# Rewriting the low-rank expert stage of a vision kernel: images interleaved, hidden rows on the partitions, gate product with an identity block, tokens normalised on GpSimd

**Profiler page.** How to read it: one execution, slowest core, us unless ns; L and a number is a source line. 1 busy time by engine, 2 the same in 40 slices (tenths; PEclk the granted TensorE clock), 3 DMA queues, 4 the chain that set the end, 5 groups by cost and what they waited for, 6 DMA issues and landing times. The chain is left out here.

```text
span 6691.7 us, 128834 instructions
## 1 busy us (share of the span) xinstructions
PE 5796.7 (87%) x44140; PEld 3230.3 (48%) x44140; DVE 3550.5 (53%) x5261; ACT 2484.9 (37%) x3334; POOL 2461.4 (37%) x2361
## 2 busy tenths in 40 slices
PE   8579999999978976668677879999999997889996
PEld 6553333333353344447565653333333335878885
DVE  4247777777746964434544446666666663441212
ACT  2225555555522212223222225555555552112221
POOL 0046556555513951110000045555555541053023
PEclk9789999999988987778757989999999998979998
DMA  4853344434324220000001453333333335667665
GB/s 147 257 178 88 92 95 92 93 92 93 89 66 138 89 59 9 0 1 1 1 0 31 116 175 106 105 107 106 108 106 106 107 99 198 195 233 237 209 225 186
DMA packets 839802, 741.85 MB, mean 111 GB/s; under 512 B 514933, under 2 KB 722454, under 8 KB 828727
## 3 DMA queue, kind: packets, MB, share of 16 engines
q1 hardware_dynamic: 827062, 710.76, 36.3%
q0 software_dynamic: 12288, 25.18, 1.1%
HBM read 463.94 MB, written 278.00 MB: 111 GB/s over the span
## 5 line engine op out<-in xcount | busy, mean ns | idle before, releaser
L1186 DVE TENSOR_REDUCE L3B_nmax<-L3B_R 128x1 bf16<-128x1024 f32 x768 | 941.1, 1227 | 635.0 <-PE L3B_R L1080 635.0
L1186 DVE TENSOR_REDUCE L0B_nmax<-L0B_R 128x1 bf16<-128x1024 f32 x768 | 937.3, 1223 | 390.5 <-PE L0B_R L1080 375.6
L1172 ACT ACTIVATE L0B_PT<-L0B_R 128x1024 f32<-128x1024 f32 x768 | 785.2, 1023 | 671.4 <-PE L0B_R L1090 642.3
L1172 ACT ACTIVATE L3B_PT<-L3B_R 128x1024 f32<-128x1024 f32 x768 | 753.5, 1022 | 575.7 <-PE L3B_R L1090 575.4
L1090 PE MATMUL L0B_R<-L0B_QS,L0B_KS 64*128 64x512 bf16 (+1 forms) x6144 | 806.4, 383 | 42.5 <-issue 36.1
L1116 PE MATMUL L3B_O<-L3B_PT,L3B_VA 128*64 128x512 f32 x3072 | 743.7, 605 | 0.0
L1090 PE MATMUL L3B_R<-L3B_QS,L3B_KS 64*128 64x512 bf16 (+1 forms) x6144 | 730.7, 377 | 2.8 <-DVE L3B_nmax L1186 2.8
L1090 PEld LDWEIGHTS L0B_R<-L0B_QS,L0B_KS 64*128 64x128 bf16 (+1 forms) x6144 | 261.2, 95 | 510.1 <-issue 210.6
L1090 PEld LDWEIGHTS L3B_R<-L3B_QS,L3B_KS 64*128 64x128 bf16 (+1 forms) x6144 | 299.6, 94 | 329.3 <-ACT L3B_PT L1172 5.7
L1111 PE MATMUL L0B_O<-L0B_PT,L0B_VA 128*32 128x256 f32 x6144 | 420.7, 391 | 2.5 <-issue 2.2
L1116 PEld LDWEIGHTS L3B_O<-L3B_PT,L3B_VA 128*64 128x64 f32 x3072 | 186.5, 136 | 371.1 <-issue 371.1
(11 more groups left out here) (406 smaller groups left out, 9182.6 us busy)
## 6 DMA issues: line engine op xcount, KB each, us to landing
L3F_weights<-in_L3F_w SPq DMA_DIRECT2D x79, 1251.0 KB, 5.8
scr_sumsL<-L3B_OT SPq DMA_DIRECT2D x96, 512.0 KB
L3C_sums<-scr_sumsL SPq DMA_DIRECT2D x96, 512.0 KB, 9.7
scr_rel<-L0R_terms SPq DMA_DIRECT2D x64, 384.0 KB
L0B_raw<-scr_rel SPq DMA_DIRECT2D x192, 128.0 KB
L3B_raw<-scr_rel SPq DMA_DIRECT2D x384, 64.0 KB
...
```

What stands on the lines that cost most here:

```text
L1172: nc.scalar.activation(PT[:, (8 * u + j) % NPT, :, :], score_pair(u, j), ACT.Exp).then_inc(s_exp, 1)
L1186: nc.vector.tensor_reduce(nmax[:, u % 2, 4 * t:4 * t + 1], pair.rearrange("p j n -> p (j n)"), AX, ALU.max, negate=True).then_inc(s_mx, 1)
```

**Timings so far.**

| | us |
|---|---|
| median of three timed runs | 6689.68 |
| the three runs | 6679.41, 6689.68, 6699.53 |
| span of the profiled execution | 6691.7 |
| in it, `L2F`: first load issued | 3335.65 |
| in it, `L2F`: last add begins | 3594.22 |

**Reference program.**

```python
h = gelu(einsum('bnd,rd->bnr', x, Wd))            # x: layer-normed tokens; exact gelu
t = h[:, 5:, :]                                   # first five tokens bypass the experts
scores = softmax(einsum('bnr,er->bne', t, Wg))
topk_w, topk_idx = top_k(scores, 1)
expert_all = einsum('bnr,esr->bnes', t, We) + be
combine = sum(take_along_axis(expert_all, topk_idx) * topk_w)
full = concatenate([h[:, :5], t + combine])
return einsum('bnr,dr->bnd', full, Wu) * gamma    # added to the residual
```

**Change tried.** The stage is written anew, for all images in straight-line code.

- **POOL** now normalises the tokens (`tok`). Statistics are taken three images ahead, one `bn_stats` between every two steps of the gate on DVE; `mv` and `rstd` have two copies.
- **PE** transposes into two banks of their own (`turned`), and ACT alone copies them out. The rank-16 product has `wd` as the weights and 512 tokens moving; the two halves of the image land on partitions 0 to 15 and 32 to 47 of one bank `H`. Gelu writes straight to `hT`, so the transposes of `hs` and their copies go.
- The gate product has 84 moving columns: the 16 new ones are an identity, so that it also returns `h` by token. Its two halves read partitions 0 to 31 and 32 to 63. DVE reads `L` in PSUM where it read `LS`.
- `full` is transposed by a plain matmul against the identity, the halves on partitions 0 to 31 and 32 to 63 of `FT`; ACT alone copies it. The last products fill two banks `outs` with two tiles each, and DVE adds two tiles at a time.
- **Order on PE** for each b: gate product of b, transposes of b+1, last products of b-1, rank-16 product of b+1, transposes of `full` of b.

```diff
-        ring = st.ps("ring", [P, 4, 512])
+        turned = st.ps("turned", [CG, 2, 512])
+        H = st.ps("H", [2 * RP, 512])
+        FT = st.ps("FT", [2 * RP, 512])
         L = st.ps("L", [P, 2, 512])
-        HT = st.ps("HT", [P, 2, 512])
-        filled = st.sem("bank_filled")
-        emptied = [st.sem("bank_emptied_scalar"), st.sem("bank_emptied_vector")]
-        norm = Norm(st, "ln", LN_EPS, X, cst["ident"], cst["gavg"], J, lambda n: ring[:, n, :], filled, emptied, early=True)
...
+        outs = st.ps("outs", [P, 2, 512])
+        tok = st.sb("tok", [P, T, C])
+        xnT = st.sb("xnT", [CG, G, HW])
...
+        mv = [st.sb(f"mv{i}", [P, T, 2]) for i in range(2)]
+        rstd = [st.sb(f"rstd{i}", [P, T]) for i in range(2)]
+        wd, wg = st.sb("wd", [CG, G, R]), st.sb("wg", [2 * RP, W])
...
+            for dst, src in ((wd[:, :, :], w["Wd"].rearrange("(k c) n -> c k n", k=G)), (wg[0:RP, :], w["Wge"]), (wg[RP:2 * RP, :], w["Wge"]),
+                             (wu[0:RP, :], w["Wu"]), (wu[RP:2 * RP, :], w["Wu"]),
+                             (gamma[:, :], w["gamma"].broadcast_to([2 * RP, C])), (rank[:, :], cst["rank"][:, 6 - NE:6]),
                              (routed[:, :], cst["routed"])):
                 sp.dma_start(dst, src).then_inc(s_w, 16)
...
+        @block.gpsimd
+        def _(pool):
+            for b in range(B):
+                pool.wait_ge(s_rs, b + 1)
+                pos(pool, s_tn, 4 * b)
...
+                for t in range(T):
+                    i = nc.gpsimd.tensor_scalar(tok[:, t, :], X[:, b * T + t, :], mv[b % 2][:, t, 0:1], rstd[b % 2][:, t:t + 1],
+                                                ALU.subtract, ALU.mult)
+                i.then_inc(s_tok, 1)
...
         def _(pe):
-            pe.wait_ge(s_w, 96)
-            pe.wait_ge(s_pre, 1)
-            with pe.Fori(0, B) as b:
-                pe.wait_ge(s_add, T * b)
-                norm.pe(nc, pe, b)
-                for t in range(T):
-                    for k in range(G):
-                        mm = nc.tensor.matmul(L[:, 0, t * R:(t + 1) * R], norm.xnT[:, k, t * P:(t + 1) * P], wd[:, k, :],
+            def turn(b):
+                pe.wait_ge(s_tok, b + 1)
+                for k in range(G):
+                    for half in range(2):
+                        pos(pe, s_tc, 4 * b + 2 * k + half - 1)
+                        for q in range(4):
+                            mm = nc.tensor.transpose(turned[:, half, q * P:(q + 1) * P], tok[:, 4 * half + q, k * CG:(k + 1) * CG],
+                                                     cst["ident"][:, :])
+                        mm.then_inc(s_tn, 1)
+            def hidden(b):
+                pos(pe, s_g, 2 * b)
+                for k in range(G):
+                    pe.wait_ge(s_tc, 4 * b + 2 * k + 2)
+                    for f in range(2):
+                        mm = nc.tensor.matmul(H[RP * f:RP * f + R, :], wd[:, k, :], xnT[:, k, f * 512:(f + 1) * 512],
                                               start=(k == 0), stop=(k == 1))
                 mm.then_inc(s_h, 1)
-                pe.wait_ge(s_g, b + 1)
-                for t in range(T):
-                    mm = nc.tensor.transpose(HT[0:RP, t // 4, t % 4 * P:(t % 4 + 1) * P], hs[:, t, :], cst["ident"][:, :])
-                mm.then_inc(s_ht, 1)
-                for e in range(2):
-                    pe.wait_ge(s_htc[e], 2 * b + 1)
-                for t in range(T):
-                    mm = nc.tensor.matmul(L[:, t // 4, t % 4 * LW:(t % 4 + 1) * LW], hT[:, t * P:(t + 1) * P], wg[:, :],
-                                          start=True, stop=True)
+            def logits(b):
+                pe.wait_ge(s_g, 2 * b + 2)
+                pos(pe, s_f, b)
+                for q in range(4):
+                    for f in range(2):
+                        mm = nc.tensor.matmul(L[:, f, q * W:(q + 1) * W], hT[RP * f:RP * f + RP, q * P:(q + 1) * P],
+                                              wg[RP * f:RP * f + RP, :], start=True, stop=True)
                 mm.then_inc(s_l, 1)
+            def turn_full(b):
                 pe.wait_ge(s_f, b + 1)
-                for t in range(T):
-                    mm = nc.tensor.transpose(HT[0:RP, t // 4, t % 4 * P:(t % 4 + 1) * P], full[:, t, :], cst["ident"][:, :])
-                mm.then_inc(s_ht, 1)
-                for e in range(2):
-                    pe.wait_ge(s_htc[e], 2 * b + 2)
-                for t in range(T):
-                    if t >= 4:
-                        pe.wait_ge(s_add, T * b + t - 3)
-                    nc.tensor.matmul(ring[:, t % 4, 0:C], fT[:, t * P:(t + 1) * P], wu[:, :], start=True, stop=True).then_inc(s_o, 1)
+                pos(pe, s_fc, b)
+                for q in range(4):
+                    for f in range(2):
+                        mm = nc.tensor.matmul(FT[RP * f:RP * f + RP, q * P:(q + 1) * P], full[:, 4 * f + q, :], cst["ident"][:, :],
+                                              start=True, stop=True)
+                mm.then_inc(s_ft, 1)
+            def products(b):
+                pe.wait_ge(s_fc, b + 1)
+                for j in range(2):
+                    pos(pe, s_add, 4 * b + 2 * j)
+                    for q in range(2):
+                        for f in range(2):
+                            mm = nc.tensor.matmul(outs[:, f, q * C:(q + 1) * C], fT[RP * f:RP * f + RP, (2 * j + q) * P:(2 * j + q + 1) * P],
+                                                  wu[RP * f:RP * f + RP, :], start=True, stop=True)
+                            if q == 1:
+                                mm.then_inc(s_o, 1)
+            pe.wait_ge(s_w, 128)
+            pe.wait_ge(s_pre, 1)
+            turn(0)
+            hidden(0)
+            for b in range(B):
+                logits(b)
+                if b + 1 < B:
+                    turn(b + 1)
+                if b > 0:
+                    products(b - 1)
+                if b + 1 < B:
+                    hidden(b + 1)
+                turn_full(b)
+            products(B - 1)
...
+            def std(b):
+                act.wait_ge(s_var, b + 1)
+                nc.scalar.activation(rstd[b % 2][:, :], rstd[b % 2][:, :], ACT.Sqrt).then_inc(s_std, 1)
+            def turned_copies(b):
+                for k in range(G):
+                    for half in range(2):
+                        act.wait_ge(s_tn, 4 * b + 2 * k + half + 1)
+                        if k == 0 and half == 0:
+                            pos(act, s_h, b)
+                        nc.scalar.copy(xnT[:, k, half * 512:(half + 1) * 512], turned[:, half, :]).then_inc(s_tc, 1)
+            def gelu(b):
                 act.wait_ge(s_h, b + 1)
...
+                pos(act, s_l, b)
+                for f in range(2):
+                    nc.scalar.activation(hT[RP * f:RP * f + R, :], H[RP * f:RP * f + R, :], ACT.Gelu).then_inc(s_g, 1)
+            for b in range(3):
+                if b == 2:
+                    turned_copies(0)
+                    act.wait_ge(s_pre, 1)
+                    gelu(0)
+                std(b)
+            for b in range(B):
                 act.wait_ge(s_sh, b + 1)
                 nc.scalar.activation(e_[:, :, :], e_[:, :, :], ACT.Exp).then_inc(s_e, 1)
...
+                if b + 1 < B:
+                    turned_copies(b + 1)
+                    gelu(b + 1)
+                if b + 3 < B:
+                    std(b + 3)
+                act.wait_ge(s_ft, b + 1)
+                pos(act, s_o, 4 * b)
+                nc.scalar.copy(fT[:, :], FT[:, :]).then_inc(s_fc, 1)
...
-            norm.dve_stats(nc, dve, 0)
-            norm.dve_tok(nc, dve, 0)
...
+            def tile_stats(b, t):
+                if b < B:
+                    V.bn_stats(st6[:, t, :], X[:, b * T + t, :]).then_inc(s_bn, 1)
+            def mean_var(b):
+                if b < B:
+                    pos(dve, s_tok, b - 1)
+                    dve.wait_ge(s_bn, T * (b + 1))
+                    for t in range(T):
+                        i = V.bn_aggr(mv[b % 2][:, t, :], st6[:, t, :])
+                    i.then_inc(s_mv, 1)
...
+            def inverse(b):
+                if b < B:
+                    dve.wait_ge(s_std, b + 1)
+                    V.reciprocal(rstd[b % 2][:, :], rstd[b % 2][:, :]).then_inc(s_rs, 1)
+            def add(b):
+                for n in range(4):
+                    f, j = n % 2, n // 2
+                    t = 4 * f + 2 * j
+                    dve.wait_ge(s_o, 4 * b + n + 1)
+                    xt = X[:, b * T + t:b * T + t + 2, :]
+                    V.tensor_tensor(xt, xt, outs[:, f, 0:2 * C].rearrange("p (t c) -> p t c", t=2), ALU.add).then_inc(s_add, 1)
+            def image(b):
+                def done(n):
+                    dve.wait_ge(s_ch, STEPS * b + n)
...
                 dve.wait_ge(s_l, b + 1)
+                V.tensor_reduce(split(mx[:, :]), lo, AX, ALU.max).then_inc(s_ch, 1)
+                tile_stats(b + 3, 0)
+                done(1)
```

(40 more changed lines are left out.)

131 lines of the change are left out of this document (58 added, 73 removed).

**After the run.** Faster: a run takes 1.6% less time than it did.

The changed kernel takes 6586.75 us (median of 4 runs, 6572.72 to 6597.88), the kernel before 6684.99 (6679.41 to 6699.53). The ratio is 0.9842, with a 95% interval of 0.9817 to 0.9868. So it is 98 us faster where 132 were forecast (6558 from a median of 6689.68): sign and range held, and the gain was a quarter smaller. The profiled execution has a span of 6596.1 us, against 6691.7.

A forecast was written before the change was run, and what follows sets the result against it. The stage was taken as a chain of eight images 30.6 us apart, engines waiting for each other. Fill, image 0, six images at 14.0 less 2, and tail end it 131.9 us earlier: 6558 us, range 6543 to 6590.

The forecast's parts named there:

- the column groups pair: On PE, the rank-16 product's eight records run side by side: 1.9 or 3.6 us; unpaired 3.5 or 7.
- the chain at 1.2 GHz: From image to image over PE's products, the gate on DVE and two adds: 15.8 us.
- fill, to the logits of image 0: Stage start, from 3340.6: statistics, POOL 4.4, transposes, copy, rank-16 product, Gelu, gate product; logits at 3358.1.
- tail: Stage end, after the six images: remaining gate, adds, products, transposes and copy, from 3449.0 to 3462.7.
- The mixed clock: Middle images: PE partly at 1.2, partly at 2.4 GHz, so 14.0 us per image, between 15.8 and 12.5.
- The slow sum, 15.8: Middle images with every step at 1.2 GHz: 15.8 us each; all six add 11 us (6569).
- The POOL operation: One normalising tensor_scalar of 192 columns on POOL: 0.55 us, eight per image, 4.4 us.
- Gelu's table load in the fill: ACT before image 0: Gelu counted at 1.1 us, table loads of 1.28 taken as hidden.
- no pairing: Rival: PE's groups do not run side by side, rounds double, 6610 us; chance 0.07.
- POOL as the pace: Rival: single `tok` makes POOL set the period, 19.5 us at 2.0 per operation, 6608 us; chance 0.08.
- the dear operation: Rival: all 64 POOL operations on the path, at 4.0 us each slower than before, 6741 us; chance 0.03.
- A gain given back outside: Rival: stages around lose part of the gain, total 6600 to 6660 us; chance 0.03.

The follow-up runs named there:

- order: Changed kernel with PE's rank-16 product of the next image put ahead of the last products of the image before: stage 125.9 us, ratio 0.9837.
- warm: Changed kernel with four superfluous products of 512 columns per image while PE would wait for the adds: stage 137.0 us, ratio 0.9828.
- the second measurement: Changed kernel, unchanged, timed and profiled again against the kernel before: median 6579.82 us, ratio 0.9837.
- one_group: Changed kernel with both halves of every product on the same row or column group, output not the reference's: stage 170.1 us, ratio 0.987.
- pool_twice: Changed kernel with POOL doing each normalisation twice, once into a spare tile: stage 185.6 us, ratio 0.9916.

**Why the forecast held, and where it was too large.**

Its mechanism was right in the points by which it could be read. PE idles behind the first half of the last products, ended by an add, 2.35 to 2.41 us in the image shown above; in three of the six images from 1 to 6 it is 1.10, since PE came last there, in two of them by 0.2 us or less. So the path over the gate and the one over PE's own work and its waits for copies are nearly of one length, which the forecast did not say. Eight records of the rank-16 product in 3.60 at clock 0.50 and 1.90 at 1.00: the column groups pair. `order` moved the rank-16 product off that chain and took 10 us away.

The terms of the chain at 1.2 GHz, forecast and measured from start to start in the image above:

| term | forecast | measured |
|---|---|---|
| half of the last products | 1.45 | 1.58 |
| rank-16 product | 3.55 | 3.39 |
| transposes of `full` | 1.9 | 1.85 |
| gate product, hand-over | 2.0 | 2.05 |
| gate to `full` | 5.95 | 5.52 |
| two adds | 0.95 | 1.06 |
| sum | 15.8 | 15.45 |

The stage by its parts, bounded by DVE's first maximum of an image (3370.85, 3379.69 and 3469.26):

| part | forecast | measured |
|---|---|---|
| fill, to the logits of image 0 | 17.5 | 23.4 |
| image 0 | 10.9 | 8.8 |
| six images | 80.0 | 89.6 |
| tail | 13.7 | 14.7 |
| stage | 122.1 | 136.5 |

Three steps failed, and all of them are sizes.

*The mixed clock, "and take 14.0".* The five images without a wait for POOL took 71.7 us where 5 x 14.0 less 4 made it 66. Both ends of the mix were right: 15.45 at the lower clock, and 12.2 to 12.6 in `warm` at the upper. The middle was a guess that the new stretches of work would bring the clock up halfway. The profile of before had already shown 0.50 with PE busy 2.50 of 2.50 us, which spoke against a clock that rises with the work. The slow sum, 15.8, would have given 75 for the five, nearer but 3 too long. The step costs 6 us.

*The POOL operation, "I take 0.55".* It is 0.99 us, beside 0.30 on VectorE (2.40 for eight). The upper bound of the prediction, two operations at the rate of an add with two streams, 1.0, was the right size. Whether the second operation is what costs was not tried. The price shows where nothing covers it, in the timeline of the kernel after (POOL's first image, and the transposes of images 0 and 2):

```profile
3351.53 7.95 POOL L2279 TENSOR_SCALAR L2F_tok<-X,L2F_mv,L2F_rstd 128x192 f32<-128x192 f32 x8 [37.16 <-DVE L2F_rstd L2419]
...
3359.62 3.67 PE L2291 MATMUL L2F_turned<-ident,L2F_tok 128*96 128x128 f32 x16 [18.89 <-POOL L2F_tok L2279]
...
3383.35 3.70 PE L2291 MATMUL L2F_turned<-ident,L2F_tok 128*96 128x128 f32 x16 [3.71 <-POOL L2F_tok L2279]
```

The fill pays 8 x 0.44, 3.5 us. Then PE waits 3.71 in image 1 for `tok` of image 2, since the image before took only 9.7 us and POOL needs 11.4 from one set of transposes to the next. With this the step costs some 7 us, the largest. The Trainium skill (GPSIMD Engine Reference, section 4.1) calls GpSimd roughly line-rate with one input; the run does not bear that out for this operation, at five ns a column, while its advice to use VectorE for elementwise work held in the fill.

*Gelu's table load in the fill.* The prediction counted 1.1 for Gelu and hid every load. ACT started this one only when `H` was there (timeline of the kernel after):

```profile
3366.25 1.28 ACT L2366 ACT_TABLE_LOAD   x1 [2.34 <-PE L2F_H L2300]
3367.55 1.20 ACT L2366 ACTIVATE L2F_hT<-L2F_H 16x512 f32<-16x512 f32 x2
```

That is 1.28 us on the path. In the middle images the load comes ahead of the wait (at 3417.63, for a Gelu at 3425.42) and is hidden as forecast. Why it comes late in the fill was not tried.

What made up for some of it was luck with the clock: image 0 was 2.1 us faster than forecast, since it ran in part at the upper clock (its transposes of `full` took 1.04 us).

ACT's steps as listed in the prediction add up to 8.2 us, not 8.4, which changes nothing.

Of the 34 us between forecast and result 14 lie in the stage. Outside it nothing was forecast, with a spread of 10 as its bound. The first pair of profiles missed 22 us there, the second 4, and the ratio of the second measurement, 0.9837, is a gain of some 109 us. So the 98 of the result is the 118 of the stage less scatter and probably a few us given back, and these two are not told apart.

The rivals: no pairing is refuted by `one_group`, POOL as the pace is refuted for the middle images of this kernel and shown for one with twice the work by `pool_twice`, and the dear operation never came near 3 us. A gain given back outside, of some 5 to 8 us, is likely but not settled.
